# DLRM tower: 64-column grams for every tile, one 32-slot XT, an f32r product for b2, idle products and a new order

### What does this kernel compute?

```python
e = jnp.stack([tbl_f[ids[:, f]] for f in range(26)], axis=1)          # 512 x 26 x 128
combined = jnp.concatenate([dense[:, None, :], e], axis=1)             # 512 x 27 x 128
inter = jnp.einsum('bfd,bgd->bfg', combined, combined)[:, TRIU_I, TRIU_J]   # 351 pairs a sample
h = jnp.concatenate([dense, inter, dense], axis=1)                     # 512 x 607
h = jnp.maximum(h @ W_top1 + b_top1, 0.0)                              # 512 x 512
h = jnp.maximum(h @ W_top2 + b_top2, 0.0)                              # 512 x 256
y = h @ W_top3                                                         # 512 x 1
```

### What does the change do?

- All tiles use one `XT` of 32 slots a sample, sample after sample; every gram is one matmul for two samples (64 loaded columns; 56 moved for tiles 0 to 2). `XT_last`, `late_cols` and the two-part copies go. The slots are laid out anew, with five repeats where there were seven, and the last group of gathers has 2 tables where it had 3 (group 3 has 4).
- The grams of every tile fill all four banks (before: two banks a tile, alternating), so a gram half of tile t waits for the pair copies of that half of tile t-1, where it waited for tile t-2. The pair copies of tiles 0 to 2 are made in two halves: 16 copies of 112 elements an engine and tile, where there were 8 of 224.
- b2 is one f32r product of 33 rows (high part in row 0, low part in row 32) for the fp32 product of one row; the last tile's `ps2` lies in another bank.
- Eight "fill" steps of four products of ones each stand in the list of TensorE: three ahead of the first one-hot product, three more before gram0.0, one among the grams of tile 1, one after rows2.2.
- `late` is cut in two steps, and the three lists have a new order.

```diff
-SLOTS = 34
-FIRST = 6
+FIRST = 4
-REPEATS = {6: [0, 33], 7: [1], 8: [2], 18: [3], 19: [4], 20: [5]}
+REPEATS = {6: [0], 17: [1], 7: [2], 18: [3], 19: [28]}
-GROUP_SLOTS = [[9, 10, 11], [12, 13, 14], [15, 16, 17], [24, 25, 26], [27, 28, 29], [30, 31, 32]]
+GROUP_SLOTS = [[8, 9, 10], [11, 12, 13], [14, 15, 16], [20, 21, 22, 23], [24, 25, 26], [30, 31]]
+FILL = 4
 PE_ORDER = """
-onehot0 dense0 onehot1 onehot2 rows0.0 onehot3 rows0.1 rows0.2 rows0.3 rows0.4 rows1.0 onehot4 rows0.5 onehot5
-rows1.1 rows1.2 rows1.3 onehot6 onehot7 gram0.0 rows1.4 gram0.1 gram0.2 rows2.0 rows1.5 gram0.3 gram1.0 rows2.1
-gram1.1 gram1.2 gram1.3 rows2.2 one0 rows2.3 bias0 rows2.4 rows2.5 hidden0 gram2.0 two0 gram2.1 rows3.0 bias1
-gram2.2 gram2.3 one1 hidden1 rows3.1 one2 two1 rows3.2 hidden2 rows3.3 rows3.4 bias2 gram3.0 gram3.1 gram3.2
-gram3.3 rows3.5 two2 late0 early3 bias3 early4 one3 one4 hidden3 hidden4 two3 two4
+fill7 fill3 fill5 onehot0 dense0 onehot1 rows0.0 rows0.1 rows0.2 onehot2 rows0.3 fill1 rows0.4 onehot3 onehot4
+onehot5 rows0.5 rows1.0 fill0 onehot6 rows1.1 rows1.2 rows1.3 onehot7 fill2 rows1.4 gram0.0 gram0.1 gram0.2
+rows2.0 rows1.5 gram0.3 gram1.0 gram1.1 fill6 rows2.1 gram1.2 rows2.2 fill4 rows2.3 rows2.4 gram1.3 rows2.5 one0
+gram2.0 bias0 hidden0 gram2.1 gram2.2 rows3.0 gram2.3 one1 two0 rows3.1 hidden1 bias1 two1 rows3.2 rows3.3 one2
+rows3.4 hidden2 gram3.0 gram3.1 rows3.5 gram3.2 gram3.3 bias2 two2 late0 late1 early3 early4 one3 one4 hidden3
+bias3 hidden4 two3 two4
 """
...
-        XT = sb("XT", [P, LAST, SIDE, SLOTS, 4])
-        XT_last = sb("XT_last", [P, P, ROWS])
-        late_cols = sb("late_cols", [P, P, 4])
+        XT = sb("XT", [P, B, ROWS])
...
             if bank[0] in ("dense", "onehot"):
-                return [copy for s in [slot] + REPEATS.get(slot, []) for copy in whole(s, src)]
+                return [(XT[:, :, s], src) for s in [slot] + REPEATS.get(slot, [])]
...
             for step, *a in steps_of(PE_ORDER):
+                if step == "fill":
+                    for _ in range(FILL):
+                        nc.tensor.matmul(psum[:, 6, 0:P], ones[:, :], ones[:, :], start=True, stop=True)
...
-                    before = t - 2 if t < LAST else t - 1
-                    if before >= 0:
-                        pe.wait_ge(pairs_act, pairs_done(before, 0))
-                        pe.wait_ge(pairs_dve, pairs_done(before, 0))
+                    if t >= 1:
+                        pe.wait_ge(pairs_act, pairs_done(t - 1, x // 2))
+                        pe.wait_ge(pairs_dve, pairs_done(t - 1, x // 2))
...
-                        for q in range(q0, q0 + QUARTER):
-                            for i in range(4):
-                                sample, at = XT[:, t, q, :, i], q % HALF * COLS
-                                last = nc.tensor.matmul(psum[32 * i:32 * i + 32, gram_bank(t) + q // HALF, at:at + COLS],
-                                                        sample[:, 0:ROWS], sample[:, FIRST:SLOTS], start=True, stop=True)
+                    cols = COLS if t < LAST else EARLY_COLS
+                    for n in range(2 * QUARTER):
+                        p, h = P * t + 4 * q0 + 2 * n, n % 2
+                        at = n // 2 * 2 * cols
+                        last = nc.tensor.matmul(gram[64 * h:64 * h + 64, x, at:at + 2 * cols], XT[:, p:p + 2, :],
+                                                XT[:, p:p + 2, FIRST:FIRST + cols], start=True, stop=True)
...
-                    nc.tensor.matmul(ps2, ones[0:1, :], b2s[:, :], start=True, stop=False)
+                    nc.tensor.matmul(ps2[t], ones_hl[:, :], b2_hl[:, :], start=True, stop=False)
```

More of the change, by code:

```diff
@@ L50 @@
 N_ONEHOT = len(ONEHOT)
-SLOT_DENSE = 6
-SLOTS_ONEHOT = [7, 8, 18, 19, 20, 21, 22, 23]
-GROUP_SLOTS = [[9, 10, 11], [12, 13, 14], [15, 16, 17], [24, 25, 26], [27, 28, 29], [30, 31, 32]]
+SLOT_DENSE = 4
+SLOTS_ONEHOT = [5, 27, 29, 6, 7, 17, 18, 19]
+GROUP_SLOTS = [[8, 9, 10], [11, 12, 13], [14, 15, 16], [20, 21, 22, 23], [24, 25, 26], [30, 31]]
 SLOTS_GATHERED = [s for slots in GROUP_SLOTS for s in slots]
@@ L74 @@
 PIECES = [(t, 0, H1) for t in range(LAST)] + [(LAST, 0, H1 // 2), (LAST, H1 // 2, H1)]
+LO_ROW = 32
 BY_DVE = [len(PIECES) - 1]
 PE_ORDER = """
-onehot0 dense0 onehot1 onehot2 rows0.0 onehot3 rows0.1 rows0.2 rows0.3 rows0.4 rows1.0 onehot4 rows0.5 onehot5
-rows1.1 rows1.2 rows1.3 onehot6 onehot7 gram0.0 rows1.4 gram0.1 gram0.2 rows2.0 rows1.5 gram0.3 gram1.0 rows2.1
-gram1.1 gram1.2 gram1.3 rows2.2 one0 rows2.3 bias0 rows2.4 rows2.5 hidden0 gram2.0 two0 gram2.1 rows3.0 bias1
-gram2.2 gram2.3 one1 hidden1 rows3.1 one2 two1 rows3.2 hidden2 rows3.3 rows3.4 bias2 gram3.0 gram3.1 gram3.2
@@ L91 @@
-rows3.5 pairs3.0 pairs3.1 relu3 hidden3
+make0 hi0 make1 hi1 dense0 hi2 rows0.0 make2 hi3 onehot0 onehot1 rows0.1 rows0.2 make3 make4 onehot2 rows0.3 hi4
+hi5 make5 onehot3 rows0.4 hi6 make6 rows0.5 rows1.0 onehot4 hi7 onehot5 rows1.1 make7 onehot6 rows1.2 weights0
+onehot7 weights1 weights2 weights3 rows1.3 weights4 rows1.4 pairs0.0 rows1.5 pairs0.1 rows2.0 pairs1.0 rows2.1
+rows2.2 rows2.3 rows2.4 rows2.5 relu0 pairs1.1 pairs2.0 rows3.0 hidden0 pairs2.1 relu1 hidden1 rows3.1 rows3.2
+rows3.3 relu2 rows3.4 hidden2 rows3.5 pairs3.0 pairs3.1 relu3 hidden3
@@ L92 @@
 """
 DVE_ORDER = """
-make0.0 make0.1 lo0 make1.0 lo1 make1.1 make2.0 make2.1 lo2 lo3 make3.0 make3.1 dense0 make4.0 lo4 make4.1 lo5
-make5.0 make5.1 make6.0 lo6 make6.1 make7.0 make7.1 lo7 weights0 weights1 pairs0.0 parts0.0 weights2 weights3
-pairs1.0 parts1.0 two0 pairs2.0 parts2.0 two1 pairs3.0 two2 parts3.0 pairs3.1 parts3.1 relu4 hidden4 two3
+make0.0 make0.1 lo0 make1.0 lo1 make1.1 dense0 make2.0 make2.1 lo2 make3.0 lo3 make3.1 make4.0 lo4 make4.1 lo5
+make5.0 make5.1 make6.0 lo6 make6.1 make7.0 make7.1 lo7 weights0 weights1 pairs0.0 pairs0.1 parts0.0 weights2
@@ L97 @@
+pairs1.0 weights3 pairs1.1 weights4 parts1.0 pairs2.0 pairs2.1 two0 parts2.0 two1 pairs3.0 parts3.0 two2
+pairs3.1 parts3.1 relu4 hidden4 two3
 """
@@ L171, in tower @@
         h1T = sb("h1T", [P, H1 // P, P])
-        b2s = sb("b2s", [1, H2])
+        b2_hl = sb("b2_hl", [LO_ROW + 1, H2], f32r)
+        ones_hl = sb("ones_hl", [LO_ROW + 1, P], f32r)
         w3s = sb("w3s", [P, H2])
@@ L175, in tower @@
         y = sb("y", [P, TILES])
+        b2s = h2w[0:LO_ROW + 1, :]
         psum = ctx.enter_context(nc.psum_tensor("psum", [P, 8, 512], fp32))
@@ L183, in tower @@
         ps1 += [gram[:, half, 0:H1 // 2] for half in range(2)]
-        ps2 = psum[:, 7, 0:H2]
+        ps2 = [psum[:, 7, 0:H2]] * LAST + [psum[:, 6, 0:H2]]
         row_id_psum = psum[:, 7, H2:H2 + 2 * max_rows].rearrange("p (w r) -> p w r", w=2)
@@ L225, in tower @@
         ps2_ready = sem("ps2_ready")
+        b2_zeroed = sem("b2_zeroed")
         h2_ready = sem("h2_ready")
@@ L229, in tower @@
         stored = sem("stored")
-        banks = [s for s in steps_of(PE_ORDER) if s[0] in ("dense", "rows", "late", "hidden")]
+        banks = [s for s in steps_of(PE_ORDER) if s[0] in ("dense", "rows", "hidden") or s == ("late", 0)]
         copied = [s for s in steps_of(ACT_ORDER) if s[0] in ("dense", "onehot", "rows", "hidden")]
@@ L262, in bank_to_XT @@
         def bank_to_XT(bank):
[L264 to L268, removed]
             if bank[0] in ("dense", "onehot"):
@@ L276, in bank_to_XT @@
             src = featT[:, banks.index(bank) % 2, 0:k * P]
[L277 to L286, removed]
+            return [(XT[:, P * t:P * (t + 1), s:s + k], src.rearrange("d (s p) -> d p s", s=k))]
         def grams_done(t, x):
-            return 4 * (t + 1) + x
+            return 4 * t + 2 * (x + 1) if t < LAST else 4 * (t + 1) + 2 * x
         def late_gram():
@@ L295, in pairs_done @@
         def pairs_done(t, x):
-            return PAIR_COPIES * (t + x + 1)
+            return PAIR_COPIES * (2 * t + x + 1)
         def pair_block(t, x, i, j):
             n = rows_of(j)
-            if x == 1:
+            if t == LAST and x == 1:
                 src = late_gram()[32 * i:32 * i + n, :, 4 * (i % 2) + j]
                 return Z[32 * j:32 * j + n, t % 2, SOURCES - 1, SIDE * i:SIDE * (i + 1)], src
[L306 to L313, removed]
+            cols, banks_of, at = (COLS, 2, HALF * x) if t < LAST else (EARLY_COLS, 4, 0)
+            dst = Z[32 * j:32 * j + n, t % 2, 0:cols // 4, SIDE * i + at:SIDE * i + at + QUARTER * banks_of]
+            src = gram[32 * i:32 * i + n, 2 * x:2 * x + banks_of, 0:QUARTER * 2 * cols].rearrange("p b (q c) -> p b q c", q=QUARTER)
+            src = src[:, :, :, cols * (i % 2):cols * (i % 2 + 1)]
+            return (dst.rearrange("p m (b q) -> p m b q", b=banks_of),
+                    src.rearrange("p b q (m x) -> p x m b q", x=4)[:, j, :, :, :])
         def by_side(tile):
@@ L321, in tower @@
                     for c in range(CHUNKS)]
+        weights += [((w2_loaded, 16 * 4), b2_hl[:, :], b2_hl[LO_ROW:LO_ROW + 1, :], b2s[:, :])]
         program = ctx.enter_context(nc.Block())
@@ L360, in _ @@
```

(61 more changed lines are left out.)

### What does the profiler show before the change?

The page is one execution under the profiler, slowest core; times in us unless marked ns, Lnnn a source line. Parts: engine busy times, 40 slices in busy tenths (PEclk is TensorE's granted clock), DMA queues, the critical chain, the costliest instruction groups (busy, mean ns, idle before and its releaser), DMA issues. The chain is left out here.

```text
span 124.1 us, 3364 instructions
## 1 busy us (share of the span) xinstructions
PE 105.1 (85%) x1384; PEld 85.0 (68%) x1384; DVE 75.8 (61%) x110; ACT 65.8 (53%) x143; POOL 70.2 (57%) x76
## 2 busy tenths in 40 slices
PE   6909996979559999969799849999969989999991
PEld 6807773657347887637598838687947859897960
DVE  6097799999982989997003979602294110967022
ACT  4035279969897399995316809531283260824020
POOL 1878778787887777878777787878783000000000
PEclk9985599999976999999999985999999999995599
DMA  1899989389896999412112121212121000000000
GB/s 48 207 235 264 260 203 261 92 234 274 217 246 118 251 359 335 137 45 65 46 48 69 48 63 48 62 49 63 48 63 42 5 0 5 0 5 0 0 0 1
DMA packets 6656, 14.01 MB, mean 113 GB/s; under 512 B 2185, under 2 KB 2954, under 8 KB 6642
## 3 DMA queue, kind: packets, MB, share of 16 engines
q1 hardware_dynamic: 4338, 9.08, 27.0%
q0 software_dynamic: 2304, 4.72, 14.9%
HBM read 13.79 MB, written 0.00 MB: 111 GB/s over the span
## 5 line engine op out<-in xcount | busy, mean ns | idle before, releaser
L377 POOL DMA_INDIRECT rows<-tbl,index x72 | 70.0, 972 | 24.1 <-issue 21.3
L491 DVE TENSOR_TENSOR onehot_dve<-onehot_ids,psum 125x2048 fp32r<-125x2048 int32 (+1 forms) x16 | 34.0, 2150 | 8.3 <-PE psum L624 5.0
L624 PE MATMUL psum<-onehot_dve,table_hi 125*128 125x512 f32 x60 | 23.0, 451 | 5.5 <-ACT table_hi L385 4.8
L521 DVE COPY Z<-psum 32x224 f32<-32x224 f32 (+5 forms) x40 | 13.8, 345 | 20.2 <-PE psum L668 12.3
L624 PE MATMUL psum<-onehot_dve,table_lo 125*128 125x512 f32 x60 | 22.1, 438 | 1.5 <-DVE table_lo L463 1.5
L385 ACT ACTIVATE XT<-psum 128x384 f32<-128x384 f32 x34 | 16.9, 508 | 11.9 <-PE psum L642 6.9
L624 PEld LDWEIGHTS psum<-onehot_dve,table_hi 125*128 125x128 f32 x60 | 12.2, 215 | 9.6 <-ACT table_hi L385 5.4
L385 ACT ACTIVATE Z<-psum 32x224 f32<-32x224 f32 (+5 forms) x40 | 12.4, 309 | 9.6 <-PE psum L668 6.3
L668 PE MATMUL psum<-XT 128*32 128x28 f32 x768 | 14.3, 230 | 3.1 <-issue 2.2
L668 PEld LDWEIGHTS psum<-XT 128*32 128x32 f32 x768 | 13.3, 160 | 5.1 <-issue 3.4
L624 PEld LDWEIGHTS psum<-onehot_dve,table_lo 125*128 125x128 f32 x60 | 12.6, 214 | 5.4 <-DVE onehot_dve L491 1.8
(11 more groups left out here) (53 smaller groups left out, 111.0 us busy)
## 6 DMA issues: line engine op xcount, KB each, us to landing
tables_raw<-tbl SPq DMA_DIRECT2D x4, 560.0 KB
onehot_ids<-ids_by_table SPq DMA_DIRECT2D x8, 256.0 KB, 5.4
tables_raw<-tbl SPq DMA_DIRECT2D x4, 448.0 KB
rows<-tbl,index POOLq DMA_INDIRECT x72, 3.7
w_raw<-w_pairs SPq DMA_DIRECT2D x1, 768.0 KB, 9.7
w1d<-w_dense SPq DMA_DIRECT2D x1, 512.0 KB
w2s<-w SPq DMA_DIRECT2D x1, 512.0 KB
tables_raw<-tbl SPq DMA_DIRECT2D x4, 65.0 KB
```

The costliest lines, as they stand in the source:

```text
L377: pool.indirect_dma_start(rows[:, t % 2, k, :], None, tables[f], bass.IndirectOffsetOnAxis(ap=index[:, t, f:f + 1], axis=0),).then_inc(gat ...
L491: nc.vector.tensor_tensor(onehot_dve[0:PART, ring_at[n][0]:ring_at[n][1], :], onehot_ids[i % 3][0:PART, :].unsqueeze(1).to_broadcast(shape ...
L521: nc.vector.tensor_copy(*pair_block(t, x, i, j)).then_inc(pairs_dve, 1)
L624: mm = nc.tensor.matmul(bank, part[i % 2][0:PART, c, :], x[0:PART, :], start=(c == 0 and part is table_hi), stop=(c == r - 1 and part is t ...
```

### How fast was the old version?

| | |
|---|---|
| time, median of 3 runs | 127.1 us (125.51 to 127.39) |
| profiled execution | 125.89 us, its span 124.1 us |
| PE busy | 105.1 us (85%), 1384 matmul records |
| VectorE / ScalarE / GpSimd busy | 75.8 / 65.8 / 70.2 us |
| span by mean granted clock, 8 to 16 us | 0.57 |
| 30 to 50 / 65 to 80 us | 0.91 / 0.89 |
| 105 to 115 / 115 to 124.1 us | 0.80 / 0.84 |
| b2 product (L724), 8 records | 3.3 us busy, the last one 1.22 us |

### Did it help?

Run time went down by 6.4%.

| | before | after |
|---|---|---|
| time, median of 4 runs each on one chip | 126.69 us (125.51 to 127.39) | 118.84 us (117.89 to 120.57) |
| ratio | | 0.936, 95% interval 0.926 to 0.947 |
| ratio again, on another chip (medians 125.2 and 119.28 us) | | 0.954, 0.943 to 0.965 |
| profiled execution / span | 125.89 / 124.1 us | 117.89 / 116.1 us |
| mean granted clock of the profiled span | 0.917 | 1.0 |

The change makes the kernel faster by 5 to 6%. The single times of one kernel lie up to 6 us apart, and they roughly follow the granted clock: in another series on one chip the kernel before took 121.11 us at a mean clock of 0.957 and 126.91 us at 0.902, but also 124.4 us at 0.958. On the chip of the second comparison the mean clock of its runs was 0.904 to 0.944, and that of the kernel after 0.971 to 1.0.

The account below looks back on a forecast made before the run. TensorE, 85% busy, was taken to bound the kernel, with the gathers about seven microseconds ahead. Terms 3.5 + 1.8 + 2 + 1 - 1.7 - 1.5 = 5.1 us gave 122.0 us, range 118.5 to 126.5.

Parts of the forecast that it names:

- the largest: One-hot stage: fills ahead of onehot0 and rows1.0 moved back, counted together as 3.5 us saved.
- The leading fills, with the move of one group of row transposes past a wait of 2.67 us: One-hot stage: fills ahead of onehot0 worth up to 3 us, rows1.0 moved back; 3.5 us counted after VectorE takes some.
- 1.8 us by rate: Grams: 128 records a tile at 3.94 us instead of 256 at 4.6, saving 0.6 us a tile, 1.8 in all.
- 2 us of stalls: Tile 1's grams: half the instructions remove most of 2.2 us issue idle and some low clock behind it, 2 us.
- b2, 1 us: The b2 products on TensorE: a saving of 1 us.
- Fills among busy work, 1.7 us lost: Fill steps among busy TensorE work: cost back 1.7 us, 0.86 each.
- Pair copies, 0.27 us each: Twice as many pair copies, 0.27 us for 112 elements against 0.39 for 224; VectorE works 4.3 us a tile, not 3.1.
- the charge of 1.5 us: Cost charged for more pair copies on VectorE and the next tile's grams waiting for them: 1.5 us.
- The floor of 119 us: Lower limit about 119 us: gathers unchanged, and the 22.6 us tail from gram3.0 starts no earlier than some 96 us.

### Why was the prediction right in its direction and its range, and what it missed?

The forecast was 122.0 us, faster, in a range of 118.5 to 126.5; measured were 118.84 us, 0.3 us above its lower end. The forecast sum was 5.1 us; the measured gain was 7.9 us on the first chip and 5.9 on the second. The terms did not come from where the forecast had them: the largest was worth next to nothing, and the main cause was not in the sum. That the total came out in the range is in part luck.

**Main cause, not in the sum: the new order of the lists.** With the order alone changed, the kernel took 120.86 us beside 125.2 (ratio 0.968, 0.959 to 0.978). With everything but the order and the fills changed it took 126.92 us. The whole took 119.28 us on the same chip (ratio 0.954, 0.943 to 0.965). So 4.3 of 5.9 us are the order's at the medians. The rest of the change, fills included, adds 1.6 us, with intervals that overlap, and adds it only in the new order.

The order works in two ways. It takes work and waits out of TensorE's way, and with it the granted clock is higher. On that chip the mean clock of single runs was 0.904 to 0.944 for the kernel before, 0.905 to 0.932 with everything but the order and the fills, 0.929 to 0.971 with the order alone and 0.971 to 1.0 for the whole. At nearly the same clock (0.944 and 0.943) a run of the kernel before took 123.67 us and one with the order alone 120.86, so an estimate from these two is 2.8 us for the work and the waits and 1.5 for the clock. At 0.971 the order alone took 119.95 and 120.74 us and the whole 120.35 and 120.8: what the rest adds may all come with the clock.

The traces show where the order saves. From the first product of tile 0's first layer to the grams of the last tile the kernel before took 26.8 us and the one with the order alone 22.2. The granted clock from 75 to 101 us was 0.96 in the kernel before and 1.0 in the others:

| us from the span's start | first layer, tile 0 | grams of the last tile | between |
|---|---|---|---|
| before | 74.70 | 101.48 | 26.8 |
| before with leading fills | 75.45 | 101.04 | 25.6 |
| order alone | 76.32 | 98.51 | 22.2 |
| all but order and fills | 79.03 | 103.55 | 24.5 |
| after | 74.32 | 95.84 | 21.5 |

The stretch of the kernel before, in TensorE's timeline, shows the work that the new order takes out of it:

```profile
78.60 0.49 PE L642 MATMUL psum<-ident,rows 128*128 128x128 f32 x3
...
79.64 0.88 PE L642 MATMUL psum<-ident,rows 128*128 128x128 f32 x6
80.77 0.66 PE L712 MATMUL psum<-ident,h 128*128 128x128 f32 x4 [0.25 <-ACT XT L385]
...
93.00 0.63 PE L712 MATMUL psum<-ident,h 128*128 128x128 f32 x4 [1.08 <-ACT h L457]
...
100.73 0.69 PE L724 MATMUL psum<-b2s,ones 1*128 1x256 f32 x2
```

The same wait and the start of the last grams in the kernel before with leading fills, at full clock:

```profile
92.54 0.63 PE L715 MATMUL psum<-ident,h 128*128 128x128 f32 x4 [0.85 <-ACT h L457]
...
101.04 3.94 PE L664 MATMUL psum<-XT_last 128*64 128x48 f32 x128
```

Nine transposes of tile 2's rows (0.41 and 0.88 us) now stand ahead of the first layer, where TensorE with the order alone waits 2.35 us for the gathers anyway; a b2 product (0.69 us) stands behind the last grams; and the longest wait for the relu is 0.45 us where it was 0.85 at full clock. That makes 2.4 us of the 3.4 by which the order alone beats the kernel with full clock in this stretch. This split is read from the traces; no run moved one of these steps alone. The forecast saw the new lists but costed one move in them, that of one group of transposes in the one-hot stage.

**The leading fills, with the move of one group of row transposes past a wait of 2.67 us, were to give 3.5 us: wrong.** The fills did lift the clock. The window of 9.3 to 16 us in the kernel before and after (length, busy, records, granted clock, DMA share, GB/s):

```profile
9.30:16.00 6.70, 6.70 (x17) 0.54 1.04 265
...
9.30:16.00 6.70, 6.06 (x27) 1.00 1.04 276
```

But put alone into the kernel before they gave 125.77 us beside 124.57 (ratio 1.012, 0.984 to 1.039), and with them alone taken out of the kernel after it took 118.89 us (118.84 with them, in another series). The one-hot stage is held by VectorE and by the gathered rows: with the fills the waits for rows grew from 2.7 to 4.3 us. The move did take away the wait for rows at 35.6 us and the half clock behind it. All this together brings the first grams forward by 1.3 us (60.84 to 59.55), the order alone by 0.9 (59.93), and the first layer of tile 0 by 0.4 (74.70 to 74.32). The step that failed is "the clock here is low, so its time comes back": the engine was slow in a stretch whose end others set.

**Grams, 1.8 us by rate and 2 us of stalls: the second was right in kind, the first too big and not due to the 64 columns.** A quarter of a tile alone came to 1.08 us from start to start at 56 columns, where it took 1.15 before, and two in a row to 2.01, where they took 2.25. So 0.3 to 0.5 us a tile is saved and not 0.6. With one matmul a sample put back, in the new `XT`, a quarter took 0.91 us, less than either. That kernel took 120.26 us (ratio 0.966; 0.954 for the whole on another chip), with 4.6 us of idle time in its grams in which TensorE waited for nothing that the trace shows. All of it together is worth some 1.2 us where the last tile's grams start, since the gathers hold TensorE twice on the way.

**b2, 1 us: right in size, not tested alone.** Eight records of 3.3 us became four of 1.5. Of these 1.8 us some 0.5 are the half clock in which the last product ran before (1.22 us, 0.69 at full clock).

**Fills among busy work, 1.7 us lost: not seen as a loss.** A step of eight records took 0.8 to 1.0 us from start to start, as forecast. With all eight steps left out the kernel took 119.42 us, no less than with them (118.84 and 119.28 in two series).

**Pair copies, 0.27 us each: right in size, 0.274 measured; the charge of 1.5 us did not arise.** In the new order no gram waits for a pair copy. In the old order one did, for 1.9 us, so it is the order that keeps this cost away.

**A cost not seen: the whole-slot copies into XT.** A ScalarE copy of 512 single floats at a step of 128 bytes took 1.15 us, and 0.9 us from one start to the next; the pair of copies that it replaced took 0.54 to 0.61 from start to start. So an estimate from these is that 14 new copies keep ScalarE busy for some 12.6 us (14 x 0.9) where 16 pairs took 9.3 (16 x 0.58). Merging the copies made them dearer. In the old order their pile-up made the first grams wait 3.1 us; in the new one these wait 0.8, about as they did before the change (0.86).

**The floor of 119 us: right in place, wrong in height.** The last grams were to start no earlier than some 96 us: they start at 95.84, after a wait for the gathers at 94.74. But the tail of 22.6 us was read from a run with half the clock in it from 111.6 to 117.9 us. At full clock the kernel before with leading fills has a tail of 19.7 us and the kernel after one of 20.3. And 96 + 22.6 is an end of the span, to which 1.8 us between span and time were still to be added. At full clock the floor is 96 + 19.7 + 1.8 = 117.5 us, and the quickest run took 117.89.

The tail makes up 2.4 us of the 8.0 by which the two profiled spans differ, and the clock in it can account for all of that: the tail of the kernel before took 22.6 us with half the clock in it and 19.7 at full clock. It is a matter of chance in each run as much as of the change: in the second series the kernel after fell to half clock in its tail too, in a run of 120.35 us, and ran 118.67 us in another.

### What carries over to other kernels?

Before a slow or a low-clock stretch is priced, look at what holds its end: here the full clock at the start gave nothing that could be measured, as gathered rows and VectorE set when the stage ended. When a supplier with a fixed pace (the gathers, 1.25 us each: 0.95 of work and 0.30 between two) is the floor, look in the list of the busy engine for work that can be done while it waits, and for work that can go behind the step that matters; that order was worth 4.3 us here, and the cheaper instructions and fills together 1.6. Read the tail of a floor from a run whose granted clock is full, or say by how much it is not.

### What did the runs show of the hardware?

- ScalarE writes single floats slowly when they lie apart: 512 floats in steps of 128 bytes took 1.15 us, the same 512 in runs of four took 0.60 us, and 512 side by side 0.595 (the copies into `h1T`). The Trainium skill, page "SBUF — State Buffer", section "Door 1: The DMA port swizzle", says that consecutive accesses to the same 16-byte line go at full bandwidth and each move to a new line costs. The trace agrees that runs of 16 bytes are as good as a contiguous row and single floats are not.
- The columns loaded set the price of these small matmuls, not those moved: with 64 columns loaded 64 records took 2.08 us at 56 moved and 2.07 at 48, and 128 took 3.91 at 8. With 32 loaded and 28 moved 64 records took 0.97 where the loaded columns lay side by side, and 1.22 where they lay 16 bytes apart, in the kernel before.
- Long runs of very short matmuls (15 ns a record in the 32-column grams) hold idle time of 0.9 to 1.4 us that no wait explains; runs of half as many records (33 ns each) hold none in the kernel after and one of 0.3 us in the one without fills. That these are fetches of instructions is a guess: the instruction queue moved 11 packets with them and 8 without.
